# Two element-wise operations of the graph stage change engines, from GpSimd to VectorE

## What was changed

The addition of `b3` and the low part of the adjacency leave the GpSimd program. VectorE computes both: `add_b3(i + 1)` and the first half of `y_lo` come right after the residual of pair i, the second half of `y_lo` stands between the statistics of the second norm, and `adj_lo_of(i + 1)` follows them, ahead of the wait for GpSimd's rough rstd. `adj_lo` is now taken from the PSUM bank that holds the transposed adjacency, and not from its copy in SBUF.

```diff
 # GpSimd
-            def add_b3(i):
-                pool.wait_ge(S["x_loaded"], 16 * (i + 1))
-                if not is_first(i):
-                    pool.wait_ge(S["x1_made"], 2 * i)
-                nc.gpsimd.tensor_tensor(xb3[:, :, :], x_in[:, :, :],
-                                        gb3_bc[:, :].unsqueeze(1).to_broadcast([P, TPP, D]),
-                                        ALU.add).then_inc(S["xb3_made"], 1)
...
-            pool.wait_ge(S["consts_in"], 16 * N_CONSTS)
-
-            def adjacency_lo(i):
-                for g in range(2):
-                    pool.wait_ge(S["adj_hi"], 2 * i + g + 1)
-                    nc.gpsimd.tensor_tensor(adj_lo[:, g, :, :], adj_t[:, g, :, :], adj_hi[:, g, :, :].bitcast(fp32),
-                                            ALU.subtract).then_inc(S["adj_lo"], 1)
 
             def pair_of_graphs(i):
                 if not is_first(i):
                     second_scales(2 * i + 1)
                     if not (isinstance(i, int) and i == 1):
                         send_rows(i - 2, 0, range(TPP - 1, TPP))
-                add_b3(i)
-                adjacency_lo(i)
                 if not is_first(i) and not (isinstance(i, int) and i == 1):
                     send_rows(i - 2, 1)
...
 # VectorE
+            def adj_lo_of(i):
+                for g in range(2):
+                    lo_part(adj_lo, bank(T_BANK, g), adj_hi, "adj_hi", "adj_lo", i, g)
+
+            def add_b3(i):
+                dve.wait_ge(S["x_loaded"], 16 * (i + 1))
+                nc.vector.tensor_tensor(xb3[:, :, :], x_in[:, :, :],
+                                        gb3_bc[:, :].unsqueeze(1).to_broadcast([P, TPP, D]),
+                                        ALU.add).then_inc(S["xb3_made"], 1)
...
-                    variances(1, lambda t: x1[:, t, :], 2 * i + 3, lambda: y_lo_of(i + 1, 0))
-                    y_lo_of(i + 1, 1)
+                    add_b3(i + 1)
+                    y_lo_of(i + 1, 0)
+                    variances(1, lambda t: x1[:, t, :], 2 * i + 3, lambda: y_lo_of(i + 1, 1))
+                    adj_lo_of(i + 1)
...
             for g in range(2):
                 y_lo_of(0, g)
+            dve.wait_ge(S["consts_in"], 16 * N_CONSTS)
+            passed(dve)
+            add_b3(0)
+            adj_lo_of(0)
```

## The computation

```python
def _gcn_layer(x, adj, W, b):
    return einsum('bnm,bmh->bnh', adj, einsum('bnf,fh->bnh', x, W)) + b
h = relu(_gcn_layer(layernorm(x), adj, W1, b1))
h = relu(_gcn_layer(h, adj, W2, b2))
x = x + _gcn_layer(h, adj, W3, b3)
scores  = layernorm(x) @ W_hash.T
buckets = mod(floor(scores * 8), 64)[:, :2]      # two experts per token, each with a capacity
x = x + mean over the two of  gelu(rows @ E1 + e1) @ E2 + e2
```

## Baseline

| | |
|---|---|
| time, median of 3 runs (lowest to highest) | 1310.06 us (1309.33 to 1310.24) |
| the profiled execution: its own time, its span | 1309.35 us, 1307.6 us |
| TensorE, VectorE, ScalarE, GpSimd busy over the span | 87%, 36%, 47%, 34% |
| the same in the stretch 180 to 425 us (245 us of the graph stage) | 198.5, 207.8, 112.2, 154.8 us |
| from the start of one H2 product to the next, two pairs' starts at 203.08 and 230.45 us | 27.37 us |
| the power operation on GpSimd, mean of 32 | 1040 ns |
| four `bn_stats` tiles, in two pieces of two | 0.74 to 0.75 us for each two |

### One profiled run, no edit

How to read it: one execution, slowest core, us unless ns; L and a number is a source line. 1 busy time by engine, 2 the same in 40 slices (tenths; PEclk the granted TensorE clock), 3 DMA queues, 4 the chain that set the end, 5 groups by cost and what they waited for, 6 DMA issues and landing times.

```text
span 1307.6 us, 23658 instructions
## 1 busy us (share of the span) xinstructions
PE 1135.6 (87%) x6129; PEld 950.6 (73%) x6130; DVE 467.2 (36%) x1383; ACT 616.2 (47%) x1136; POOL 442.7 (34%) x472
## 2 busy tenths in 40 slices
PE   6588887788886826999999999999999999999995
PEld 5477776777776725778787778777777777777774
DVE  2588888878888850111111111011011100101110
ACT  3244444445444423556454655555544544444551
POOL 4256666655666541211211221122111111221121
PEclk9789999889999867999999999999999999999998
DMA  9422232221222013769777987888666675666631
GB/s 319 137 82 81 89 113 83 66 60 56 76 66 70 21 33 100 250 208 274 241 234 213 284 249 211 255 253 251 211 185 210 206 212 173 202 198 205 202 76 14
DMA packets 156789, 211.45 MB, mean 162 GB/s; under 512 B 11800, under 2 KB 137429, under 8 KB 155744
## 3 DMA queue, kind: packets, MB, share of 16 engines
q1 hardware_dynamic: 136800, 191.27, 44.8%
q0 software_dynamic: 19968, 19.94, 8.5%
HBM read 181.99 MB, written 47.26 MB: 175 GB/s over the span
## 4 chain that ended last, share of the span: by engine, by line
PE 68%; DVE 15%; issue 5%; POOL 4%; SPq 3%; ACT 2%; DMA 1%; POOLq 1%; ACTq 0%; DVEq 0%
PE ps L1092 29%; PE ps L1076 27%; DVE rstd L748 6%; PE ps L962 5%; PE ps L951 4%; POOL expert_rows L429 3%; PE ps L1060 2%; DVE rows L753 2%; DVE prod L760 1%; DVE s_lo L704 1%; POOL rstd L437 1%; ACT h L632 1%; SPq L273 1%; DVE picked L810 1%; DVE pos L815 1%
## 5 line engine op out<-in xcount | busy, mean ns | idle before, releaser
L1092 PE MATMUL ps<-w_sb,h 128*128 128x256 f32 (+1 forms) x1728 | 390.9, 382 | 2.8 <-issue 1.7
L1076 PE MATMUL ps<-xt,w_sb 128*128 128x128 f32 (+1 forms) x2048 | 364.8, 334 | 21.4 <-ACT h L632 21.1
L515 POOL DMA_INDIRECT out_dram<-y_out,row_i x104 | 159.1, 1530 | 645.8 <-DVE y_out L925 482.4
L1076 PEld LDWEIGHTS ps<-xt,w_sb 128*128 128x128 f32 x2048 | 293.3, 192 | 92.0 <-ACT h L632 29.1
L1092 PEld LDWEIGHTS ps<-w_sb,h 128*128 128x128 f32 (+1 forms) x1728 | 303.3, 179 | 72.1 <-issue 8.3
L632 ACT ACTIVATE h<-ps,eb_t 128x128 f32<-128x128 f32 (+1 forms) x512 | 198.2, 422 | 92.4 <-PE ps L1076 75.8
L632 ACT ACT_TABLE_LOAD x64 | 82.1, 1283 | 291.1 <-PE ps L1076 285.6
L925 DVE SCALAR_TENSOR_TENSOR y_out<-ps,xr,y_bias 128x256 f32<-128x256 f32 x108 | 48.0, 479 | 340.5 <-PE ps L1092 340.5
L909 DVE COPY xt<-ps 128x256 f32<-128x256 f32 x64 | 36.0, 562 | 363.0 <-PE ps L1060 363.0
L429 POOL DMA_INDIRECT expert_rows<-payload,slot x128 | 131.1, 1025 | 72.6 <-DVE payload L832 37.4
L540 ACT ACTIVATE h_t<-ps,gb_sb 128x256 f32<-128x256 f32 x128 | 54.0, 475 | 139.7 <-PE ps L962 139.7
(11 more groups left out here) (112 smaller groups left out, 1251.0 us busy)
## 6 DMA issues: line engine op xcount, KB each, us to landing
w_sb<-in_L_ffn_W_dram SPq DMA_DIRECT2D x128, 1024.0 KB, 5.8
expert_rows<-spare_rows SPq DMA_DIRECT2D x64, 130.0 KB, 5.3
x_in<-in_x_dram SPq DMA_DIRECT2D x16, 512.0 KB, 3.3
adj_in<-in_adj_dram SPq DMA_DIRECT2D x16, 512.0 KB
eb_bc<-in_L_ffn_b_dram SPq DMA_DIRECT2D x64, 128.0 KB, 5.2
out_dram<-x SPq DMA_DIRECT2D x16, 512.0 KB, 3.4
xr<-expert_rows SPq DMA_DIRECT2D x22, 260.0 KB
xr<-expert_rows SPq DMA_DIRECT2D x42, 130.0 KB
```

The lines of the kernel that those rows point to most:

```text
L515: nc.gpsimd.indirect_dma_start(out=out, out_offset=bass.IndirectOffsetOnAxis(ap=row_i[0:m, u, c:c + 1], axis=0), in_=y_out[0:m, u, c, :], ...
L1076: last = nc.tensor.matmul(ps[:, H_BANK + f % H_BANKS, 0:w], w1_sb[:, u, k, half(f)], xt[:, u % 2, k, 0:w], start=(k == 0), stop=(k == KD - 1))
L1092: last = nc.tensor.matmul(y_bank(at, m), h[:, u % 2, f, at * P:at * P + m], w2_sb[:, u, f, :], start=(f == 0), stop=(f == JF - 1))
```

## Timing with the edit

The edit saved 5.7% of the run time.

The changed kernel takes 1235.03 us (median of 4 runs, 1234.15 to 1235.82) against 1310.15 us: ratio 0.9427, 95% interval 0.9411 to 0.9444, 75.1 us less. The profiled execution took 1234.25 us, with a span of 1232.5 us.

What follows compares the result with a forecast made beforehand. The prediction took TensorE's 4.83 us wait before H2, with VectorE late for S2's low part, as the limit. From 1310 us it took 45 for the wait and 8 for the clock: 1257 us, between 1240 and 1276.

Steps and rivals of the forecast that it cites:

- GpSimd's two operations hold the multiplication: VectorE's last rstd multiplication stands 5.47 us, shut out by GpSimd's 2.37 + 2.50 us; it should fall to 0.2 us.
- The way to slower that the prediction named: GpSimd's row sends hold the multiplication; stall stays, VectorE carries 2.6 us more per pair, 1346 us; chance of slower 0.03.
- What the work costs on VectorE: VectorE takes over two subtractions of 0.69 us each and an addition estimated at 1.2 us, filling time until y_hi.
- S2's low part 3.2 us earlier, 1.6 us of wait left: Before H2, S2's low part comes 3.2 us earlier and TensorE still waits 1.6 us; 45 us over 14 pairs.
- The clock: Shorter wait keeps TensorE's clock up: H2 shrinks 1.4 us, 0.8 us gets through; 11 us over 14 pairs, counted as 8.

## Looking back

### Why the prediction was right in direction and cause, and too small by 22 us

The main cause of the 75.1 us: before, one VectorE multiplication of four numbers per row stood for 5.47 us in nearly every pair of graphs, because GpSimd's addition and subtractions, 2.37 + 2.50 us, kept VectorE out. Everything up to S2's low part lay behind it on VectorE, and TensorE stood still for 4.83 us before the H2 product. With both operations on VectorE the multiplication takes 0.16 us. Putting useless operations of the same size back on GpSimd, with nothing waiting for them, brought the hold back at 5.46 us and the time to 1344.1 us; five power operations that keep GpSimd as long busy on four numbers per row left every step at 0.16 us and the time at 1269.9 us.

The Trainium skill, page "SBUF — State Buffer", sections "Who interferes with whom" and "Summary: rules for kernel authors", says that a VectorE instruction with two SBUF inputs contends with a GpSimd instruction that reads SBUF, and that the second of the two to issue is blocked until the first finishes. This case's traces agree in that the multiplication ends 0.03 us after GpSimd's last large operation. They differ in two points: in the later pairs the multiplication starts, on record, 0.63 us before the addition that holds it, and the power operation, which reads SBUF too, drew no VectorE instruction out.

Point by point:

- **GpSimd's two operations hold the multiplication.** Right, as above. The way to slower that the prediction named, that the row sends hold it, did not come about: in the changed kernel a send runs from 193.91 to 194.95 us, and the rstd steps in that time take 0.16 to 0.17 us.
- **What the work costs on VectorE.** Right: 1.2 us estimated for the addition and 1.225 measured, 0.69 for a subtraction and 0.68 measured. The addition lies where VectorE waited for y_hi in any case: with the addition alone put back on GpSimd, VectorE idled for 1.26 us there.
- **S2's low part 3.2 us earlier, 1.6 us of wait left.** Right in size: the wait went from 4.83 to 1.48 us. It shrank in 15 pairs and not in 14, so it was 49.1 us and not 45. (The lists count 16 waits; the one of 2.2 us in the first pair, before O3, is the same in both kernels.)
- **The clock.** This is the step that failed. The prediction put what H2 gains at 1.4 us per pair, which is right, let only 0.8 us of it through because VectorE would then be the limit at S3's low part, and took three quarters of that: 8 us. Measured, H2 fell from a mean of 4.68 us to 3.29, 20.9 us over 15 pairs, and all of it arrived. VectorE is not the limit there: from the end of H2 to the start of O3 the kernels before and after both take 4.63 us (207.28 to 211.91, 201.05 to 205.68), the first of S3's low parts is done at 205.00 us, 0.68 us before TensorE starts O3, and before the second VectorE idles 0.32 us until ScalarE's high part is there. The kernel before with TensorE kept busy in its wait shows the term by itself: H2 at 3.29 us, 21.5 us less, with the hold untouched.
- **Left out.** The new order on VectorE makes the second half of y_lo before the last statistics, and TensorE's waits for it, 4.8 us in all, are gone from the list; the prediction gave this no term.
- **GpSimd's time was taken as free.** The prediction gave it no term. In the kernel before a pair took 27.7 us, and GpSimd waited for other engines for 3.26, 1.21 and 2.47 us in one pair. At 22.7 us it is not free: the power operations above cost 34.9 us against the changed kernel without holding anything, by way of later row sends and scales. By that run, ending the hold alone would have brought about 40 of the 75 us; the rest needed GpSimd's time as well, which the change gave back too.

49.1 + 20.9 + 4.8 = 74.8 us, against 45 + 8 in the prediction. Of the 22 us that it was short, the clock term makes 12.9, the wait 4.1 and y_lo 4.8.

The split into the hold and GpSimd's time rests on a substitute: five powers take 5.03 us where the old operations took 4.87, so the 34.9 us may be somewhat too large.

### What to carry to other kernels

A VectorE instruction of a few numbers that shows microseconds, where its neighbours of the same size take 0.16 us, is standing still: look for the operation on the other engine that ends within hundredths of a microsecond of it, and move that one. A wait of TensorE costs more than its length when the clock falls with it (here 1.4 us more per pair on 4.8 us); read the pace of the matmuls that follow, and count that term in full unless another engine's idle time in the same stretch says otherwise. When an engine is relieved and the loop gets shorter, check which queue fills the new period.

### What the runs showed of the hardware that was not expected

- One small VectorE instruction can be held through several GpSimd operations in a row. In the first pair of the kernel before, three VectorE steps were held by one GpSimd operation each (2.34, 1.19, 1.19 us); in later pairs one step was held through all three (5.47 us), without coming in between. In the first pair the step starts just behind the operation that holds it (56.27 against 56.20), in later pairs ahead of it. Whether that decides was not tried.
- The held instruction starts on record about 0.63 us before GpSimd's operation does (194.14 against 194.77 before; 221.89 against 222.52 with x + b3 alone), while the row send ahead of it is still running, though 0.16 us would have been enough to finish. Whether GpSimd's record starts late or it takes hold earlier is open.
- The third rstd step, a tensor by constants with one SBUF input, was held too (1.19 us in the first pair). Beside the power operation on four numbers per row, 1.04 us long, no VectorE instruction was drawn out: score products with two SBUF inputs took 0.41 to 0.44 us.
- A stand of 1.5 us left the granted clock of TensorE at 1.00; after one of 4.8 us it was 0.66 over the next product, and with only x + b3 on GpSimd, after a stand of 4.3 us in the mean (65.1 us over 15 pairs), the product took 4.58 to 5.25 us instead of 3.29. The length of the stand does not settle it: with the power operations in GpSimd's place TensorE stood 1.95 to 1.99 us before Y in 13 pairs, and Y took 5.38 us in six of them (granted 0.68 from 224.4 to 229.8 us) and 3.69 in the other seven (1.00 from 199.7 to 203.5).
